# Two message-passing and expert layers on one core: four column groups, one product per edge column, transfers inside stages

## The chip, the cores and the metric

One NeuronCore of one Trainium2 chip runs one program of about 55,000 instructions. The metric is the device time of one execution in microseconds (us). The engines are TensorE (PE; its weight loads are listed apart as PEld), VectorE (DVE), ScalarE (ACT), GpSimd (POOL) and SyncE (SP); each has its own instruction queue, and DMAs are issued from the queues of SP, ACT and POOL.

## What is computed

The graph has 3125 nodes of 256 features and 50,000 edges (src uniform; dst = floor(3125 u^2), u uniform, sorted). Cut to what matters:

```python
for l in range(3):                       # graph convolutions
    h = (h * norm_src[:, None]) @ W[l]
    h = segment_sum(h[src], dst) * norm_dst[:, None] + b[l]   # relu after the first two
x = x + h                                # then a top-2-of-16 mixture of experts (256-512-256), layer norm
# second layer: graph attention with 4 heads of 64
e = exp(leaky_relu(el[src] + er[dst]));  w = e / segment_sum(e, src)[src]
heads = segment_sum(w[:, hd] * (h @ W)[dst], src)            # elu, added to x
# then a top-2-of-8 mixture of experts with gelu
```

## The kernel before

Nodes lie in 25 tiles (windows) of 128. The stages follow each other; each is a `Block`, and between two blocks all engines meet at a barrier.

**setup** (L198): SP loads the edges, x, all small weights and tables, and waits for the edges alone (L216), after all these issues. POOL makes constants.

**place_edges** (L530): an edge's bucket is (window of src, group of dst); with GROUP = 1152 there are 3 groups and 75 buckets. Each bucket gets whole chunks of 128 edges; EC = 480 chunks are provided for. DVE makes one mask per bucket (L602), PE counts, SP moves two rows of `col` (L669 to L671) that the ranks need, PE ranks the edges of a bucket (L703) and DVE picks them (L636). The edges lie in 400 columns of 125. For every column the loop at L646 makes a one-hot of the lane (L650, eight columns in one instruction), a one-hot of the chunk times dst's number in its group (L654), ACT scales the lane's one-hot by the row of src (L680), and PE adds two products, one for the number (`slot_a`, L713) and one for row times number (`slot_ab`, L715); a division gives the row (L658 to L665).

**count_edges** (L739) builds the matrix of edge counts: for each chunk PE multiplies a one-hot of rows by a one-hot of numbers (1152 wide, three products of 384, L798) into one of two PSUM regions of three banks, by the parity of the bucket. DVE makes the one-hots, rows for eight chunks at once (L773), numbers for one (L776), in buffers for 16 chunks. ACT waits for a bucket's last chunk, copies the region out (L821, L822) and clears it (L825); SP stores it. POOL reads each chunk's bucket from a table, waits until that bucket's region is cleared, and grants the chunk (L809); PE waits for the grant.

**degrees, convolutions** (L854, L915): the counts come back as blocks of 384 columns (SP, L979) and are multiplied with the messages (L1047).

**mixture** (L2006), twice: `prefetch` (L1391), a block of its own in which ACT issues the expert weights in transfers of 2 MB (8, then 4); then `moments`, `norm_dense` (its SP stores xn, L1263, and DVE waits for these after five tiles), `choose`, `sort_whole`, `experts`, `combine`.

**gat_sum** (L1783), the attention: in groups of eight chunks, POOL gathers 128 rows for each chunk (L1855) into buffers for four groups, DVE and ACT make the weights, PE sums (L1887). All EC chunks are gone through. An empty lane fetches the first row of its chunk's group.

Of the kernel before, what the change touches and what calls it, by code (L numbers as in the profile page):

```python
# [20 lines left out]
F32 = mybir.dt.float32  # L21
F16 = mybir.dt.float16
# [16 lines left out]
GROUPS, GROUP = 3, 1152  # L39
BUCKETS = TILES * GROUPS  # L40
EC = -(-((EDGES + BUCKETS * P) // P) // 32) * 32
BLOCK, BLOCKS = GROUP // 3, GROUPS * 3
# [3 lines left out]
REGION = 3 * 512  # L46
# [8 lines left out]
GW = HD + 2 * HEADS  # L55
assert EP * EM == EDGES and TILES % RING == 0 and EM % RING == 0 and PM % RING == 0
# [42 lines left out]
def run(eng, turns, per, body):  # L99

    with eng.Fori(0, turns - 1) as i:
        for r in range(per):
            body(i, r, 2 * per)
    for r in range(per):
        body(turns - 1, r, per - r)
# [18 lines left out]
def allocate(nc, ctx):  # L126
# [17 lines left out]
    k.block_at = sb("block_at", [P, BLOCKS])  # L144
    k.place = sb("place", [P, TILES, 3], F16)
    k.zero_h = sb("zero_h", [P, BLOCK + 4], F16)
# [51 lines left out]
def setup(k, x, src, dst, edge_src, edge_dst, jobs):  # L198
# [3 lines left out]
    with ctx:  # L202
        loaded, made, cleared = sem("loaded"), sem("made"), sem("cleared")
# [3 lines left out]
        def _(sp):  # L207
            sp.dma_start(edge_src, src.rearrange("(p m) -> p m", p=EP)).then_inc(loaded, 16)
            sp.dma_start(edge_dst, dst.rearrange("(p m) -> p m", p=EP)).then_inc(loaded, 16)
            sp.dma_start(k.x[:, 0:TILES - 1, :],  # L210
                         x[0:(TILES - 1) * P, :].rearrange("(t p) d -> p t d", p=P)).then_inc(k.x_loaded, 16)
            sp.wait_ge(cleared, 1)
            sp.dma_start(k.x[0:LAST, TILES - 1, :], x[(TILES - 1) * P:NODES, :]).then_inc(k.x_loaded, 16)
            for job in jobs:
                job(sp)
# [3 lines left out]
        def _(dve):  # L219
            dve.memset(k.x[:, TILES - 1, :], 0.0).then_inc(cleared, 1)  # L220
# [8 lines left out]
        def _(pool):  # L229
# [15 lines left out]
            link(pool.iota(k.block_at[:], pattern=[[P * TILES, BLOCKS]], base=0, channel_multiplier=0, **loose))  # L245
# [169 lines left out]
def sort_whole(k, s, batch):  # L415
# [8 lines left out]
    with ctx:  # L424
# [12 lines left out]
        block = ctx.enter_context(nc.Block())  # L437

# [63 lines left out]
class Slots:  # L502
# [6 lines left out]
    def __init__(self, k, ctx):  # L509
# [5 lines left out]
        self.row = sb("row", [P, EC], F16)  # L515
        self.owner = sb("owner", [1, EC], I32)
        self.bank = sb("bank", [1, EC], I32)
        self.ends = sb("ends", [1, BUCKETS], I32)
# [11 lines left out]
def place_edges(k, s):  # L530
# [10 lines left out]
    with ctx:  # L541
# [3 lines left out]
        lane_ready, laneb_ready, chunk_ready, used, placed = (  # L545
            sem(n) for n in ("lane_ready", "laneb_ready", "chunk_ready", "used", "placed"))
# [13 lines left out]
        int_a, int_b = edges(I32), edges(I32)  # L560
        win, part_b, dst_f, group, part_a = (edges() for _ in range(5))
# [6 lines left out]
        lane_hot, lane_b = wide([2, batch, P], F16)[0:EP], wide([2, batch, P], F16)[0:EP]  # L568
        chunks = wide([2, batch, EC], F16)[0:EP]
        assert at <= E0 * 2048  # L570
        small = sb("small", [P, 8])
# [9 lines left out]
        slot_a, slot_ab = ps[:, 6, 0:EC], ps[:, 7, 0:EC]  # L581
        turns = EM // (2 * batch)
        assert EM % (2 * batch) == 0
# [3 lines left out]
        def _(dve):  # L587
# [9 lines left out]
            link(dve.tensor_scalar(part_a, part_a, 1.0, None, ALU.add))  # L597
# [28 lines left out]
            link(dve.tensor_scalar(region[:], s.owner[:], 1, None, ALU.bitwise_and))  # L626
# [17 lines left out]
            shape = [EP, batch, P]  # L644
            number = k.iota_h[0:EP, 0:P].unsqueeze(1).to_broadcast(shape)
            with dve.Fori(0, turns) as i:  # L646
                for h in range(2):
# [1453 lines left out]
```

## Time and profile before

| | us |
|---|---|
| median of three runs (lowest to highest) | 3095.73 (3095.14 to 3096.07) |
| the profiled execution | 3096.22 |
| its span, first to last instruction | 3094.5 |
| PE busy | 2353.1 (76%) |
| DVE busy | 1738.4 (56%) |
| POOL busy | 831.5 (27%) |
| ACT busy | 785.0 (25%) |
| mean granted TensorE clock | 0.843 |

The rows come from one execution. Busy time is the union of an engine's instructions; durations of neighbours overlap, so the distance of their starts is what one costs. "<-" names what ended an idle time: an instruction of another engine, a DMA, PEq (PE's sequencer, at a barrier), or "issue", where nothing that the profile shows was waited for. PEclk is the granted share of 2.4 GHz, where the clock has two levels, 1.2 and 2.4 GHz.

### The profile page before, as it was taken

The page shows a single profiled execution, that of the slowest core. Times are in us where ns is not written, and L with a number is a line of the kernel's source. Part 1 is how long each engine was busy: PE and PEld are TensorE (multiplying, and loading weights), DVE is VectorE, ACT ScalarE, POOL GpSimd, SP SyncE. Part 2 cuts the span into 40 slices and gives each one's busy share as a digit, 9 for nine tenths or more (in the row PEclk, how much of TensorE's full clock was granted, in tenths as well). Part 3 has the DMA queues.
Part 4 walks back from the last instruction along what each step waited for, and adds up shares of the span by engine and source line. Part 5 has one row for each costly group of instructions (what it writes and reads, how often), then busy time and mean ns, then how long its engine had stood idle before and what let it go on. Part 6 is the DMA issues. An engine that isn't in the chain of part 4 may idle for free. (4 is left out here: it accounts for less than half of the span.)

```text
span 3094.5 us, 55297 instructions
## 1 busy us (share of the span) xinstructions
PE 2353.1 (76%) x14877; PEld 1842.4 (60%) x14878; DVE 1738.4 (56%) x4418; ACT 785.0 (25%) x2194; POOL 831.5 (27%) x845
## 2 busy tenths in 40 slices
PE   3898777757998999994459982487787877048994
PEld 1343444335887887884359961476676665047992
DVE  4999888774332332220653336567777765764334
ACT  0387555522111111000133332211111110133331
POOL 0000000013001001000033235277777773213216
PEclk8799999988999999997579985678888777558995
DMA  3000222223323333335212221011111137312224
GB/s 68 0 0 0 66 74 70 74 74 108 112 92 101 111 117 94 97 98 181 88 42 69 72 66 57 21 30 30 29 29 29 30 27 18 109 43 63 68 61 128
DMA packets 157534, 204.76 MB, mean 66 GB/s; under 512 B 46162, under 2 KB 117380, under 8 KB 157412
## 3 DMA queue, kind: packets, MB, share of 16 engines
q1 hardware_dynamic: 107156, 115.36, 12.1%
q0 software_dynamic: 31632, 62.59, 10.3%
q10 hardware_dynamic: 18624, 25.17, 2.4%
q8 instruction: 79, 1.29, 0.2%
q14 instruction: 43, 0.35, 0.0%
HBM read 139.28 MB, written 63.27 MB: 65 GB/s over the span
## 5 line engine op out<-in xcount | busy, mean ns | idle before, releaser
L1047 PE MATMUL ps<-big 128*128 128x256 bf16 (+1 forms) x5625 | 638.1, 274 | 18.7 <-DMA big<-convs_held 18.7
L1047 PEld LDWEIGHTS ps<-big 128*128 128x128 f16 x5625 | 551.9, 98 | 93.8 <-DMA big<-convs_held 19.5
L1855 POOL DMA_INDIRECT gat_sum_msg<-gat_table,gat_sum_idx x480 | 457.5, 953 | 222.8 <-issue 143.5
L1887 PE MATMUL ps<-big,gat_sum_hot 128*128 128x260 f32 x960 | 311.1, 480 | 112.4 <-DVE big L1943 112.3
L1887 PEld LDWEIGHTS ps<-big,gat_sum_hot 128*128 128x128 f32 x960 | 213.0, 239 | 188.5 <-DVE big L1943 153.4
L798 PE MATMUL ps<-big 128*128 128x384 f16 (+1 forms) x1440 | 262.6, 335 | 72.0 <-POOLq L809 49.1
L798 PEld LDWEIGHTS ps<-big 128*128 128x128 f16 x1440 | 141.3, 98 | 193.7 <-issue 118.4
L1943 DVE TENSOR_TENSOR big<-big,ps 128x260 f32 x480 | 204.0, 425 | 76.5 <-issue 38.7
L1604 PEld LDWEIGHTS ps<-moe_experts_x_t,moe_experts_w 128*128 128x128 f32 x1920 | 229.1, 196 | 4.9 <-issue 1.9
L1604 PE MATMUL ps<-moe_experts_x_t,moe_experts_w 128*128 128x128 f32 x1920 | 229.7, 279 | 1.1 <-DVE moe_experts_x_t L1557 1.1
L1615 PE MATMUL ps<-big,moe_experts_hid_t 128*128 x960 | 217.8, 380 | 3.3 <-ACT moe_experts_hid_t L1540 3.3
L776 DVE TENSOR_SCALAR big<-iota_h,slots_number 128x1152 f16<-128x1152 f16 x480 | 211.3, 516 | 0.0
L1519 POOL DMA_INDIRECT moe_experts_rows<-xn_table,moe_experts_idx x120 | 129.5, 1079 | 285.9 <-ACT moe_experts_idx L1545 248.9
L1540 ACT ACTIVATE moe_experts_hid_t<-ps,moe_b_t 128x128 f32<-128x128 f32 x480 | 136.8, 370 | 274.1 <-PE ps L1604 274.0
L1615 PEld LDWEIGHTS ps<-big,moe_experts_hid_t 128*128 128x128 f32 x960 | 177.7, 190 | 26.4 <-issue 4.7
L985 POOL DMA_INDIRECT big<-counts,alias_count_at x9 | 8.3, 917 | 668.9 <-issue 668.9
L993 POOL DMA_DIRECT2D pieces<-big x75 | 59.6, 959 | 444.9 <-DVE big L1126 426.5
L1561 DVE COPY moe_experts_w<-big 128x1024 f32 x124 | 86.1, 694 | 159.3 <-PE ps L1604 157.0
L1822 ACT COPY big<-ps 128x512 f32<-128x512 f32 x120 | 66.6, 587 | 410.9 <-PE ps L1870 410.7
L1879 PEld LDWEIGHTS ps<-big 128*128 128x128 f32 x960 | 145.5, 235 | 33.5 <-issue 30.6
L1178 DVE SCALAR_TENSOR_TENSOR convs_v<-ps,deg_in,conv_b 128x256 f32<-128x256 f32 x75 | 36.3, 484 | 220.0 <-PE ps L1047 218.4
L715 PE MATMUL ps<-big 125*128 125x480 f16 x400 | 147.6, 369 | 16.0 <-ACT big L680 16.0
(345 smaller groups left out, 3363.2 us busy)
## 6 DMA issues: line engine op xcount, KB each, us to landing
big<-counts SPq DMA_DIRECT2D x120, 480.0 KB, 4.4
counts<-big SPq DMA_DIRECT2D x75, 288.0 KB, 2.3
big<-in_L_ffn_w ACTq DMA_DIRECT2D x8, 2048.0 KB, 18.6
y_table<-moe_experts_y SPq DMA_DIRECT2D x120, 128.0 KB, 2.0
pieces<-big POOLq DMA_DIRECT2D x75, 192.0 KB, 2.6
big<-in_L_ffn_W ACTq DMA_DIRECT2D x4, 2048.0 KB, 17.2
gat_sum_msg<-gat_table,gat_sum_idx POOLq DMA_INDIRECT x480, 2.4
xn_table<-moe_gate_xn SPq DMA_DIRECT2D x50, 128.0 KB, 1.7
```

Of the source, the lines that this page charges most:

```text
L715: last = pe.matmul(slot_ab, lane_b[:, h, r, :], chunks[:, h, r, :], start=False, stop=False, skip_group_check=True)
L776: dve.tensor_scalar(numbers[:, h * batch + r, 0:GROUP], k.iota_h[:, 0:GROUP], s.number[:, bass.ds(i * (2 * batch) + (h * batch + r), 1)], ...
L798: last = pe.matmul(flat[:, bass.ds(here[n % batch] + j * 512, width)], rows[:, n // batch % 2, n % batch, :], numbers[:, n % (2 * batch), ...
L1047: last = pe.matmul(sums[u % 2][:, 0:width], adj[:, jj % 2, w, i * P:(i + 1) * P], part[:, n % 2, q, w, 0:width], start=(w == 0 and q == 0) ...
L1519: pool.indirect_dma_start(out=rows[:, r, :], out_offset=None, in_=xn_table[:, :], in_offset=bass.IndirectOffsetOnAxis(ap=idx[:, r:r + 1], ...
L1540: last = act.activation(hid_t[:, r % 2, f * P:(f + 1) * P], ps[:, 4 + r % 2, f * P:(f + 1) * P], func, bias=moe.b1_t[:, bass.ds(mine[r], 1 ...
L1604: last = pe.matmul(ps[:, 4 + r % 2, f * P:(f + 1) * P], w1[:, r % 2, h * FF + f * P:h * FF + (f + 1) * P], x_t[:, r % 2, h * P:(h + 1) * P ...
L1615: last = pe.matmul(ps[:, 6 + r % 2, 0:D], hid_t[:, r % 2, f * P:(f + 1) * P], w2[:, :, f * D:(f + 1) * D], start=(f == 0), stop=(f == KF - 1))
L1855: pool.indirect_dma_start(out=msg[:, g, c, :], out_offset=None, in_=table[:, :], in_offset=bass.IndirectOffsetOnAxis(ap=idx[:, g, c:c + 1] ...
L1879: last = pe.matmul(left[:, c * HEADS:(c + 1) * HEADS], hot_t[:, g % 2, c, :], rows[:, bass.ds(windows[c], 1), HD + HEADS:GW], start=True, ...
L1887: pe.matmul(sums[c], hot[:, g, c, :], val[:, g % 2, c, :], start=True, stop=True).then_inc(summed, 1)
L1943: dve.tensor_tensor(here, here, sums[c], ALU.add).then_inc(added, 1)
```

## The change

There are four groups of 800 columns, so 100 buckets, and EC becomes 496. The number of an edge in its group (plus 1024) is multiplied by a power of two that stands for its row, so that one product places both; the row is read back from the exponent, the number from the mantissa. The placing loop and the counting loop are written out instead of looped, and the one-hot of the lane (of the row) is made by one instruction for each column (chunk). count_edges has four regions of two banks and four staging buffers; POOL grants four chunks at a time, and SP, not ACT, reads where a bucket ends and tells ACT. The counts lie as rows of 3200 columns, and the extra rows are fetched in one gather instead of nine. setup issues the edges alone; x and the small loads are issued by SP at the start of place_edges. `prefetch` is gone: SP issues the first mixture's weights in moments (2), choose (2) and sort_whole (4), the second's in gat_sum (4). The core of the diff:

```diff
-GROUPS, GROUP = 3, 1152
+GROUPS, GROUP = 4, 800
+HALF = GROUP // 2
+REGIONS, REGION = 4, 2 * 512
-EC = -(-((EDGES + BUCKETS * P) // P) // 32) * 32
+EC = -(-((EDGES + BUCKETS * P) // P) // 16) * 16
...
 def place_edges(k, s, jobs):
...
-            link(dve.tensor_scalar(part_b, int_b, 1.0, None, ALU.add))
+            link(dve.tensor_scalar(power, int_b, 63.0, 8388608.0, ALU.add, ALU.mult))
...
-            link(dve.scalar_tensor_tensor(group, dst_f, float(2 * GROUP), group, ALU.is_ge, ALU.add))
+            for g in range(2, GROUPS):
+                link(dve.scalar_tensor_tensor(group, dst_f, float(g * GROUP), group, ALU.is_ge, ALU.add))
...
-            with dve.Fori(0, turns) as i:
-                for h in range(2):
-                    cols = bass.ds(i * (2 * batch) + h * batch, batch)
-                    dve.wait_ge(used, i * 2 + (h + 1))
-                    dve.tensor_tensor(lane_hot[:, h], number, lane[:, cols].unsqueeze(2).to_broadcast(shape),
+            for n in range(batches):
+                if n >= 2:
+                    dve.wait_ge(used, n - 1)
+                for r in range(batch):
+                    one = slice(n * batch + r, n * batch + r + 1)
+                    dve.tensor_scalar(lane_hot[:, n % 2, r, :], k.iota_h[0:EP, 0:P], lane[:, one], None,
                                       ALU.is_equal).then_inc(lane_ready, 1)
-                    for r in range(batch):
-                        one = bass.ds(i * (2 * batch) + (h * batch + r), 1)
-                        dve.tensor_scalar(chunks[:, h, r, :], k.iota_h[0:EP, 0:EC], chunk[:, one], part_a[:, one],
-                                          ALU.is_equal, ALU.mult).then_inc(chunk_ready, 1)
+                    dve.tensor_scalar(chunks[:, n % 2, r, :], k.iota_h[0:EP, 0:EC], chunk[:, one], part_a[:, one],
+                                      ALU.is_equal, ALU.mult).then_inc(chunk_ready, 1)
             dve.wait_ge(placed, 1)
...
-            link(dve.reciprocal(tmp, tmp))
-            link(dve.tensor_tensor(s.row[:], slot_ab, tmp, ALU.mult))
...
+            link(dve.tensor_copy(s.number[:], slot))
+            link(dve.tensor_scalar(low, bits, 23, None, ALU.logical_shift_right))
+            link(dve.tensor_scalar(number, low, -float(72), 0.0, ALU.add, ALU.max))
+            link(dve.tensor_scalar(s.row[:], number, -1.0, None, ALU.add))
+            link(dve.tensor_scalar(low, bits, 13, MANTISSA - 1, ALU.logical_shift_right, ALU.bitwise_and))
+            link(dve.tensor_copy(s.number[:], low))
+            link(dve.tensor_tensor(k.dst_slot[:], s.number[:], s.group_at[:], ALU.add))

         @block.sync
         def _(sp):
+            for job in jobs:
+                job(sp)
             sp.wait_ge(col_ready, 1)
...
+            for n in range(EM):
+                h, r = n // batch % 2, n % batch
+                pe.wait_ge(chunk_ready, n + 1)
+                pe.wait_ge(scaled, n + 1)
+                last = pe.matmul(slot, lane_p[:, h, r, :], chunks[:, h, r, :], start=False, stop=False, skip_group_check=True)
+                if r == batch - 1:
                     last.then_inc(used, 1)
...
 def count_edges(k, s, counts):
...
+            for n in range(EC):
+                if n >= 2 * batch and n % batch == 0:
+                    dve.wait_ge(built, n - batch)
+                dve.tensor_scalar(rows[:, n // batch % 2, n % batch, :], k.iota_h[:, 0:P], s.row[:, n:n + 1], None,
+                                  ALU.is_equal).then_inc(row_ready, 1)
+                dve.tensor_scalar(numbers[:, n % (2 * batch), 0:GROUP], k.iota_h[:, 0:GROUP], s.number[:, n:n + 1], None,
+                                  ALU.is_equal).then_inc(number_ready, 1)
+
+        @block.gpsimd
+        def _(pool):
+            for b in range(batches):
+                for need in chunk_values(k, pool, s.need, 2 * b, 2, 1, BUCKETS):
+                    pool.wait_ge(evacuated, need)
+                    pool.sem_inc(granted, 1)
...
-                for j in range(3):
-                    width = BLOCK + (j == 2)
+                if n % 4 == 0:
+                    pe.wait_ge(granted, n // 4 + 1)
+                for j in range(2):
+                    width = HALF + j
...
         @block.scalar
         def _(act):
             for b in range(BUCKETS):
...
+                act.wait_ge(full, b + 1)
+                if b >= STAGES:
+                    act.wait_ge(stored[b % STAGES], 16 * (b // STAGES))
...
+            for b in range(BUCKETS):
+                if b < BUCKETS - 1:
+                    sp.wait_ge(built, chunk_values(k, sp, s.ends, b, 1, 1, EC)[0])
+                else:
+                    sp.wait_ge(built, EC)
+                sp.sem_inc(full, 1)
+                if b:
+                    store(b - 1)
...
-def prefetch(k, name, jobs):
...
+def load_beside(block, jobs):
+
+    @block.sync
+    def _(sp):
+        for job in jobs:
+            job(sp)
...
-    prefetch(k, moe.name + "_weights", loads)
-    moments(k, moe.name + "_ln", k.x)
+    moments(k, moe.name + "_ln", k.x, loads=loads[0:2])
...
-        choose(k, moe, softmax_first, key[:], node[:], valid[:])
+        choose(k, moe, softmax_first, key[:], node[:], valid[:], loads[2:4])
...
-            sort_whole(k, s, 5)
+            sort_whole(k, s, 5, loads[4:])
...
-                [lambda eng, w=w: load_experts(k, eng, moe0, w, 0, E0) for w in range(2)])
+                [lambda sp, w=w, g=g: load_experts(k, sp, moe0, w, g, g + 4) for g in range(0, E0, 4) for w in range(2)])
...
-        gat_sum(k, gat_table, gat_rows, acc, k.big[:, E1 * 2048:E1 * 2048 + TILES * D])
+        gat_sum(k, gat_table, gat_rows, acc, k.big[:, E1 * 2048:E1 * 2048 + TILES * D],
+                [lambda sp, w=w: load_experts(k, sp, moe1, w, 0, E1) for w in range(2)])
```

## Rows read from the trace of the kernel before

**Rows 1.** Windows: busy us (instructions) of PE, PEld, DVE, ACT, POOL; clock, DMA, GB/s.

```profile
116.00:303.00 187.00, 168.35 (x802) 78.40 (x802) 183.58 (x452) 152.40 (x425) 0.00 (x0) 0.98 0.00 0
...
310.00:651.00 341.00, 264.72 (x1446) 142.00 (x1446) 279.40 (x542) 171.21 (x226) 0.00 (x0) 0.96 0.21 66
```

**Rows 2.** Timeline, setup: start, us, engine, line, what, count [idle before <-releaser].

```profile
1.64 0.42 SPq L210 DMA_DIRECT2D x_sb<-in_x  x1
...
27.16 3.07 SPq L1385 DMA_DIRECT2D moe_b_sb<-in_L_ffn_b  x1
...
5.21 0.18 POOL L247 IOTA place<- 128x25 f16 x1
...
30.84 0.37 DVE L589 TENSOR_SCALAR big<-big 125x400 int32<-125x400 int32 x1 [29.16 <-PEq L202]
```

**Rows 3.** Groups by line: busy, mean ns of one | idle before, releaser.

```profile
L602 DVE TENSOR_SCALAR big<-big 125x400 f16<-125x400 f16 x75 | 13.1, 278 | 0.0
...
L636 DVE COPY_PREDICATED big<-big,ps 125x400 f32<-125x400 uint16 x75 | 42.0, 601 | 6.3 <-PE ps L703 5.8
```

**Rows 4.** Timeline of DVE, stretches of the first sort, place_edges and count_edges.

```profile
1561.24 0.52 DVE L454 TENSOR_SCALAR moe_sort_chunks<-iota_h,moe_chunk 128x64 f16<-128x64 f16 x3
...
201.03 1.31 DVE L650 TENSOR_TENSOR big<-iota_h,big 125x1024 f16<-125x1024 f16 x1
...
202.16 2.70 DVE L654 TENSOR_SCALAR big<-iota_h,big 125x480 f16<-125x480 f16 x8
...
402.68 3.52 DVE L776 TENSOR_SCALAR big<-iota_h,slots_number 128x1152 f16<-128x1152 f16 x8
```

**Rows 5.** Timeline of DVE: end of the placing loop, count_edges' start and end.

```profile
302.46 0.66 DVE L658 COPY slots_number<-ps 128x480 f32<-128x480 f32 x1 [2.60 <-PE ps L719]
...
309.98 0.07 DVE L768 MEMSET big<- 128x16 f16 x1 [0.64 <-PEq L541]
...
650.72 1.40 DVE L1223 BATCH_NORM_STATS2 ln_stats<-x_sb 128x6 f32<-128x256 f32 x4 [7.67 <-PEq L749]
```

**Rows 6.** Waits in count_edges (310 to 648): us in total, times, longest.

```profile
DVE big L773 <- PE ps L798: 53.7, 46, 4.5
...
PE ps L798 <- POOLq L809: 49.1, 48, 2.2
```

**Rows 7.** ACT: its timeline in count_edges, and a group by line.

```profile
334.81 1.11 ACT L821 CAST big<-ps 128x1152 uint16<-128x1152 f32 x1
...
337.13 1.11 ACT L821 CAST big<-ps 128x1152 uint16<-128x1152 f32 x1
...
L1822 ACT COPY big<-ps 128x512 f32<-128x512 f32 x120 | 66.6, 587 | 410.9 <-PE ps L1870 410.7
```

**Rows 8.** Timeline of PE in count_edges.

```profile
435.51 4.21 PE L798 MATMUL ps<-big 128*128 128x384 f16 x24 [1.24 <-POOLq L809]
...
440.22 0.99 PE L798 MATMUL ps<-big 128*128 128x384 f16 x5 [0.50 <-issue]
```

**Rows 9.** ACT's weight issues on the timeline, and the moments' group by line.

```profile
1431.72 37.71 ACTq L1369 DMA_DIRECT2D big<-in_L_ffn_w  x8
...
L1223 DVE BATCH_NORM_STATS2 moe_ln_stats<-x_sb 128x6 f32<-128x256 f32 x50 | 16.5, 411 | 56.2 <-PEq L1394 56.2
```

**Rows 10.** Windows: the weight loads, the moments, choose and sort of the first mixture.

```profile
1431.00:1470.00 39.00, 0.00 (x0) 0.00 (x0) 0.11 (x1) 0.00 (x0) 0.00 (x0) 0.53 1.00 342
...
1470.00:1482.00 12.00, 0.00 (x0) 0.00 (x0) 10.60 (x53) 0.23 (x1) 0.00 (x0) 0.50 0.90 287
...
1512.00:1580.00 68.00, 10.30 (x117) 7.93 (x117) 57.95 (x267) 17.37 (x53) 13.14 (x11) 0.50 0.00 1
```

**Rows 11.** gat_sum: POOL's group by line, and windows amid and near the end.

```profile
L1855 POOL DMA_INDIRECT gat_sum_msg<-gat_table,gat_sum_idx x480 | 457.5, 953 | 222.8 <-issue 143.5 <-ACT gat_sum_idx L1815 79.3
...
2200.00:2285.00 85.00, 66.50 (x322) 54.45 (x323) 60.94 (x167) 11.26 (x33) 64.29 (x68) 0.83 0.15 29
...
2530.00:2615.00 85.00, 60.44 (x257) 49.17 (x256) 45.59 (x115) 8.42 (x23) 47.65 (x50) 0.71 0.86 22
```

More of the change, by code:

```diff
@@ L45 @@
 PIECES = 3
-REGION = 3 * 512
 HW = D + 4
@@ L412, in owners, with sort_whole @@
     return values
-def sort_whole(k, s, batch):
+def sort_whole(k, s, batch, loads):
     nc = k.nc
@@ L437, in sort_whole @@
         block = ctx.enter_context(nc.Block())
+        load_beside(block, loads)
         @block.vector
@@ L749, in count_edges @@
     with ctx:
[L750 to L752 removed]
+        row_ready, number_ready, built, full, copied, staged, evacuated, granted = (
+            sem(n) for n in ("row_ready", "number_ready", "built", "full", "copied", "staged", "evacuated", "granted"))
+        STAGES = 4
+        stored = [sem(f"stored{j}") for j in range(STAGES)]
         batch, W = 8, GROUP + 4
@@ L813, in _ @@
             for b in range(BUCKETS):
-                here = ps[:, 3 * ((b + 1) % 2):3 * ((b + 1) % 2) + 3, :]
-                if b < BUCKETS - 1:
-                    act.wait_ge(built, chunk_values(k, act, s.ends, b, 1, 1, EC)[0] + 2 * batch)
-                else:
-                    act.wait_ge(built, EC + 2 * batch)
-                if b >= 2:
-                    act.wait_ge(stored[b % 2], 16 * (b // 2))
-                act.copy(stage[:, b % 2, :].rearrange("p (j d) -> p j d", d=BLOCK), here[:, :, 0:BLOCK]).then_inc(staged, 1)
@@ L823, in _, with store @@
                 act.wait_ge(staged, b + 1)
                 act.wait_ge(copied, b + 1)
-                act.copy(here[:, :, 0:BLOCK + 1],
-                         k.zero_h[:, 0:BLOCK + 1].unsqueeze(1).to_broadcast([P, 3, BLOCK + 1])).then_inc(evacuated, 1)
+                act.copy(here[:, :, 0:HALF + 1],
+                         k.zero_h[:, 0:HALF + 1].unsqueeze(1).to_broadcast([P, 2, HALF + 1])).then_inc(evacuated, 1)
         @block.sync
         def _(sp):
-            for b in range(BUCKETS):
+            def store(b):
@@ L1200, in _, with moments @@
         pool.wait_ge(added, 1)
-def moments(k, name, src, loaded=None, row=None):
+def moments(k, name, src, loaded=None, row=None, loads=()):
     nc = k.nc
@@ L1215, in moments @@
             add_row(k, block, sem, *row)
+        load_beside(block, loads)
         @block.vector
@@ L1388, with choose @@
 SMALL_LOADS = 64
-def prefetch(k, name, jobs):
-    ctx, sem, sb = phase(k, name)
-    with ctx:
-        block = ctx.enter_context(k.nc.Block())
-        @block.scalar
-        def _(act):
-            for job in jobs:
-                job(act)
-def choose(k, moe, softmax_first, key, node, valid):
+def load_beside(block, jobs):
[3 more added lines that the diff above has]
+            job(sp)
+def choose(k, moe, softmax_first, key, node, valid, loads):
     nc = k.nc
@@ L1417, in choose @@
         wide = [P, TILES, e]
+        load_beside(block, loads)
         @block.gpsimd
@@ L1780, in _, with gat_sum @@
                 dve.tensor_copy(w_all[:, half, HD:HD + 8], ps[:, 2, half * 8:half * 8 + 8]).then_inc(done, 1)
-def gat_sum(k, table, rows, acc, room):
+def gat_sum(k, table, rows, acc, room, loads):
     nc, ps = k.nc, k.ps
@@ L1807, in gat_sum @@
         sums = [ps[:, 3 + c % 4, 0:W] for c in range(G)]
+        load_beside(block, loads)
         @block.scalar
```

226 lines of the change are left out of this document (92 added, 134 removed).

## The prediction

> **What bounds the kernel now.** No single engine bounds it: the program is a row of stages, each closed by a barrier of all engines, so I read it stage by stage. First the busy time of each engine by stage. In the stage that puts the edges into chunks of 128 (place_edges' last loop) VectorE (DVE) is busy 183.58 of 187 us and TensorE (PE) 168.35; in count_edges DVE is busy 279.40 of 341, PE 264.72, and the granted clock is 0.96 of full, so nearly always at 2.4 GHz [rows 1]. So DVE leads both, and in count_edges some 60 us are lost to something else. Then the timelines at the barriers: where an engine's idle time ends with another's sequencer (PEq) it stood at a barrier. Last, for every line that the change touches, the cadence of its instructions (start to start, not their duration, since they overlap). I sum against the profiled execution: 3096.2 us, span 3094.5; the median of the runs is 0.5 lower.
>
> **Setup.** DVE's first edge instruction starts at 30.84, after 29.16 us of idle: SyncE (SP) issues x, the weights and the small tables before its closing wait, and its last issue ends at 30.23 [rows 2]. GpSimd (POOL) is done at 5.4. After the change SP issues only the two edge loads (at 0.9 and 1.3 us); the barrier then waits for POOL, whose iotas get some 0.5 us shorter, and costs the 0.6 us that it costs now: start at about 5.6. **-25.2** (-23.5 if the 400 KB land no earlier than with x behind them). The 19 other issues move, all, to SP's queue in place_edges, ahead of the transfer of two rows that the ranks wait for. They take 30.23 - 1.64 = 28.6 us and end near 34.5; the two rows are ready 25.6 + 5.4 us after 5.6, near 36.6. Hidden, with 2 us to spare; should it fail, it costs what it overruns.
>
> **Head and ranks of place_edges.** 75 buckets become 100. One more comparison costs 0.6, 25 masks more (L602: 13.1 us for 75) 4.4, PE's lag behind them, the wider owner products and one more copy 0.9, an estimate from instructions 496 wide instead of 480: **+5.9**. L636 picks a bucket's ranks, 42.0 busy and 6.3 idle for 75, so 0.644 each [rows 3]; 25 more: **+16.1** (+13.5 if the handshake with PE tightens to DVE's 0.54).
>
> **The placing loop.** PE loses one of two products per column of edges (0.21 us each by its 802 [rows 1]), but DVE sets the pace: a batch of eight takes 3.65 us from L650 to L650, which is 1.13 for L650 and eight L654 at 0.315. The change replaces L650, one wide comparison for eight columns, by eight narrow ones (128 wide). The trace has no such instruction; its nearest rows are L454 (64 wide, same kind, one operand by pointer: three in 0.52, the last lasting 0.23, so 0.146 each) and L776 (1152 wide: eight in 3.52, the last 0.51, so 0.430) [rows 4]. Between them 1088 elements cost 0.284, so a cadence is 0.129 + n/3830 us. 128 wide: 0.163 (bounds 0.146, and 0.175 of L602 at 400). L654 at 496 instead of 480: 0.319. A column costs 0.482 against 0.456; 400 columns 192.7, and 1.6 until the last product is in, against 186.0 from 116.50 to 302.46: **+8.3**. So dropping the product gives nothing, and the stage gets longer. ScalarE (ACT), 152.40 busy for 400 columns, 0.38 each, stays under. Behind the loop [rows 5] the reciprocal (3.2) goes; seven instructions of 0.45 to 0.69 make 3.6 instead of 6.9: **-3.3**.
>
> **count_edges.** DVE's own work now: 1.14 (L773, of L650's shape) + 8 x 0.430 = 4.58 per batch of eight chunks, 274.6 for 60. It takes 333 from 309.98 until it goes idle 7.67 us before 650.72 [rows 5]: 58 us of stalls. The waits say which: DVE on PE (L773) 53.7, PE on POOL's grant (L809) 49.1 [rows 6]. A bucket's PSUM region is one of two, and ACT takes 2.32 us from one evacuation to the next (334.81 to 337.13), while the third bucket of a window has three chunks, 1.7 us. After: DVE needs 0.163 + (0.129 + 800/3830 = 0.338) = 0.501 a chunk, 248.5 us for 496. Four regions: ACT's two long instructions lose 352 elements each; L1822 (512 wide, 0.587) against L821 (1152, 1.116) gives 0.83 ns an element, so 2.32 - 0.58 = 1.74 a bucket [rows 7], 7.0 us for a window's four, against 18 chunks x 0.501 = 9.0. I counted the inputs' chunks: 9, 4, 3, 2 in a usual window (10, 4, 3 before), 441 filled of 496 (429 of 480). With these, ACT ends the fourth bucket 7.2 us after the first was full, before the next first one (9.0), and a region is asked for again four buckets later: no wait. PE: a batch of 24 products takes 4.71 start to start (435.51 to 440.22) [rows 8]; eight fewer take a third of the 4.21 off: 3.3, under 4.0. SP now also reads a bucket's end, waits and tells ACT, ahead of its store; behind that wait stand one store and the next signal, against ACT's 1.74: hidden. POOL's load and two waits per eight chunks are lighter than its eight now. The end (last product, ACT, store, barrier) costs an estimated 4.6 instead of 7.67, as PE no longer trails DVE by a batch. 248.5 + 4.6 = 253.1 against 340.5: **-87.4**.
>
> **Expert weights.** Before both mixtures DVE stands at the barrier of the block in which ACT issues the weights, 56.2 us together; the first eight issues alone take 37.71 [rows 9]. Both blocks go: with their own barriers 38.0 and 15.4. In the first mixture two of eight transfers (4 MB) are issued in the moments, two in choose, four in the sort. At 342 GB/s they need 12.3, 12.3 and 24.6 us; the moments last 12, choose and sort 68 together, with the DMA engines idle [rows 10]: covered. Only the first pair reaches into norm_dense, whose SP stores then wait behind it, and DVE behind them after five tiles: +2 (0 to 13). **-36.0**. In the second the 8 MB go beside the start of gat_sum: **-15.4**, the gathers there late by some us, but POOL has slack from its four buffers: +1 (0 to 10).
>
> **gat_sum.** 480 gathers become 496. POOL is the bound: 0.953 and a gap of 0.30 each, 68 in 85 us. In the empty chunks at the end all lanes fetch one row, and the transfers' share is 0.86 instead of 0.15: 50 in 85 us, 1.7 each [rows 11]. 12 more at 1.25 and 4 more empty at 1.68: **+21.7**. The convolutions, 760 us, read the same 768-byte pieces at another stride and stay bound by PE: 0.
>
> **Sum.** -25.2 + 5.9 + 16.1 + 8.3 - 3.3 - 87.4 - 36.0 - 15.4 + 21.7 + 1 = -114.3. 3096.2 - 114.3 = 2981.9; as the median lies, 2981.5.
>
> **Rivals.**
> (1) The clock. PE's products fill 800/2400 = 0.333 of 0.501 us per chunk, two thirds, in short pieces. In gat_sum, where PE also works in bursts, the granted clock is 0.83 [rows 11]; in count_edges now 0.96 with PE some 70% filled. At 1.2 GHz a batch needs 5.3 + 0.5 us against DVE's 4.0. Half the time low would make PE's mean 4.55: 62 x 0.54 = +33; a quarter low is absorbed by the 8 to 16 chunks built ahead. About +20 in between: 3002. The Trainium skill (TensorE: Matmul & The Clock Gate, A second HAM failure mode: psum-queue depth-cycling) speaks for this: a stream that moves through PSUM banks and idles briefly between its products had its clock go back and forth and lost throughput. The trace of count_edges, at 0.96, does not agree so far. 10%.
> (2) Grants still late. POOL grants four chunks at once, for the last one's bucket; if half of today's 58 us stays, 3011. For: L809 is the wait of now. Against: the fourth bucket back is evacuated 2 us before it is needed. 10%.
> (3) The placing and counting instructions are cheaper unrolled than in loops (their 0.129 would hold register work): 1792 x 0.015 = -27, 2955. Against: L602, unrolled, fits the same line. 6%.
> (4) Slower than before: unrolled streams of hundreds of instructions feed DVE more slowly than loops. DVE gets 800 + 992 such instructions; from 114/1792 = 64 ns more each the gain is gone; at 100 ns the time is 3161. The longest like stream here, L602, runs at 0.175 without it. The Trainium skill (Runtime: NRT & Kernel Launch, Instruction fetch mechanics) says that code is fetched in order ahead of its use, mostly hidden; L602's 0.175 agrees. 3%.
> (5) Moved transfers collide (norm_dense, gat_sum, the two rows): up to +23, 3005. 5%. The forecast itself: 66%.
>
> **Range.** The cadence's bounds on 896 narrow instructions give -15 to +11, setup +2, ranks -3, clock, grants and collisions up to some +38: 2962 to 3020, which leaves out (3), (4) and the ends of (1) and (2). This kernel can be told from no change from about 0.2% on. Faster 0.96, same 0.01, slower 0.03.
>
> **What would show it.** Right: DVE's first edge instruction at 5.6; L654's successor 0.48 a column and the stage longer; the chunk's two comparisons 0.50 apart, no wait on POOL in the listing, count_edges near 253; DVE's idle before the moments near 1 us; 62 groups of gathers, the last seven slow. Wrong: PE waits in count_edges or a granted clock under 0.9; DVE waits on SP in norm_dense beyond 4 us; cadences off the line 0.129 + n/3830.

## The result and the profile after

The changed kernel takes 2974.72 us (median of four, 2974.32 to 2976.52) against 3095.9 for the kernel before on the same chip (3095.14 to 3097.96): a ratio of 0.9609, interval 0.9592 to 0.9625, 3.9% faster. The forecast was 2981.5 us, the range 2962 to 3020. The profiled execution took 2974.3 us with a span of 2972.6, 121.9 less than the span before, where the sum said 114.3.

First the stages. Each begins with the first instruction of DVE in it, so the times below are differences of two starts on DVE's timeline in the two profiled executions (only the convolutions end with the end of DVE's last instruction in them).

| stage | before | after | change | forecast |
|---|---|---|---|---|
| setup, to DVE's first edge instruction | 30.8 | 6.5 | -24.4 | -25.2 |
| place_edges: head, to the first pick | 34.9 | 41.3 | +6.5 | +5.9 |
| place_edges: picks and conversion | 50.8 | 66.4 | +15.6 | +16.1 |
| place_edges: placing loop | 186.0 | 193.6 | +7.6 | +8.3 |
| place_edges: behind the loop | 7.5 | 4.2 | -3.3 | -3.3 |
| count_edges | 340.7 | 252.3 | -88.5 | -87.4 |
| convolutions | 760.9 | 757.9 | -3.0 | 0 |
| from their end to the first mixture's moments | 39.6 | 1.4 | -38.1 | -38.0 |
| its moments and norm_dense | 43.25 | 43.27 | 0 | +2 |
| gat_sum | 644.9 | 668.6 | +23.7 | +22.7 |
| gat_finish and what follows, to the second moments | 60.6 | 45.3 | -15.3 | -15.4 |
| all others | 894.5 | 891.8 | -2.7 | 0 |

The page of the changed kernel, busy times:

```profile
PE 2301.2 (77%) x14159; PEld 1762.9 (59%) x14160; DVE 1746.1 (59%) x5311; ACT 795.2 (27%) x2253; POOL 840.3 (28%) x851
```

The windows of the changed kernel, columns as in [rows 1]: the placing loop, count_edges, and a stretch amid and one near the end of gat_sum.

```profile
115.00:305.00 190.00, 147.06 (x395) 37.85 (x395) 190.00 (x790) 158.51 (x395) 0.00 (x0) 0.98 0.00 1
312.00:564.00 252.00, 213.01 (x1000) 96.06 (x1000) 248.15 (x993) 168.40 (x300) 0.00 (x0) 0.99 0.23 83
...
2100.00:2185.00 85.00, 63.28 (x338) 49.78 (x336) 62.73 (x169) 12.34 (x36) 64.57 (x68) 0.92 0.16 30
2430.00:2515.00 85.00, 66.36 (x248) 52.80 (x247) 47.38 (x120) 7.28 (x20) 41.01 (x43) 0.65 0.80 20
```

Both edge loops now show DVE busy from end to end: 190.00 of 190 and 248.15 of 252 us, where count_edges had 279.40 of 341 before. The granted clock in count_edges is 0.99, so rival (1) did not come. The last line has the slow end of gat_sum, as [rows 11] has it; but its 43 gathers aren't spread over its 85 us, since POOL starts the last gather at 2489.84, 60 us into the window.

DVE's timeline of the changed kernel, at the start of place_edges, in the placing loop and around the end of count_edges:

```profile
6.47 0.37 DVE L594 TENSOR_SCALAR big<-big 125x400 int32<-125x400 int32 x1 [4.80 <-PEq L212]
...
123.83 0.24 DVE L656 TENSOR_SCALAR big<-iota_h,big 125x128 f16<-125x128 f16 x1
123.99 0.40 DVE L658 TENSOR_SCALAR big<-iota_h,big 125x496 f16<-125x496 f16 x1
124.31 0.24 DVE L656 TENSOR_SCALAR big<-iota_h,big 125x128 f16<-125x128 f16 x1
...
307.76 0.67 DVE L663 COPY slots_number<-ps 128x496 f32<-128x496 f32 x1 [0.88 <-PE ps L719]
...
559.07 0.24 DVE L770 TENSOR_SCALAR big<-iota_h,slots_row 128x128 f16<-128x128 f16 x1
559.23 0.41 DVE L772 TENSOR_SCALAR big<-iota_h,slots_number 128x800 f16<-128x800 f16 x1
559.57 0.24 DVE L770 TENSOR_SCALAR big<-iota_h,slots_row 128x128 f16<-128x128 f16 x1
...
564.27 1.08 DVE L1224 BATCH_NORM_STATS2 ln_stats<-x_sb 128x6 f32<-128x256 f32 x3 [4.12 <-PEq L748]
```

The starts give the cadences that the prediction took from the line 0.129 + n/3830: the narrow instruction 0.16 (123.99 - 123.83; forecast 0.163), a column 0.48 (124.31 - 123.83; forecast 0.482), and a chunk 0.50 (559.57 - 559.07; forecast 0.501). The durations, 0.24 and 0.40, add up to more than the 0.48 from start to start: the instructions overlap, and a sum of durations would have forecast 0.64 a column.

The waits of the changed kernel from 312 to 564 us (us in all, times, longest):

```profile
ACT big L813 <- SPq L832: 77.7, 39, 23.7
PE ps L800 <- DVE big L770: 23.0, 44, 0.7
PE ps L800 <- DVE big L772: 11.8, 15, 0.9
```

DVE's 53.7 us on PE and PE's 49.1 us on POOL's grants [rows 6] are gone; what remains is PE and ACT waiting for work, which costs nothing while DVE is busy throughout. ACT takes 1.73 us from one bucket to the next where they queue (forecast 1.74 [rows 7]), as its timeline shows:

```profile
399.67 0.82 ACT L813 CAST big<-ps 128x800 uint16<-128x800 f32 x1
...
401.40 0.82 ACT L813 CAST big<-ps 128x800 uint16<-128x800 f32 x1
```

And the groups by line that answer to [rows 3, 9, 11]:

```profile
L643 DVE COPY_PREDICATED big<-big,ps 125x400 f32<-125x400 uint16 x100 | 54.7, 598 | 9.5 <-PE ps L708 9.5
...
L1224 DVE BATCH_NORM_STATS2 moe_ln_stats<-x_sb 128x6 f32<-128x256 f32 x50 | 16.5, 409 | 2.7 <-PEq L197 2.7
...
L1852 POOL DMA_INDIRECT gat_sum_msg<-gat_table,gat_sum_idx x496 | 473.9, 955 | 229.2 <-issue 148.5
```

54.7 + 9.5 for 100 picks is 0.642 each (forecast 0.644), and DVE's idle time ahead of the mixtures' moments fell from 56.2 to 2.7 us. So most terms of the sum came out near their size; the misses are small, and they are taken up behind the experiments.

### The profile page after: what moved, and what is told of

Same layout as the page of the kernel before. It is cut to its first block and busy times, and to the rows that moved or that the text cites. A ratio compares the mean times of both kernels' runs of the same rounds, so it can differ in the third digit from the quotient of the medians.

```text
span 2972.6 us, 51662 instructions
## 1 busy us (share of the span) xinstructions
PE 2301.2 (77%) x14159; PEld 1762.9 (59%) x14160; DVE 1746.1 (59%) x5311; ACT 795.2 (27%) x2253; POOL 840.3 (28%) x851
## 3 DMA queue, kind: packets, MB, share of 16 engines
q1 hardware_dynamic: 171660, 138.93, 15.3%
## 5 line engine op out<-in xcount | busy, mean ns | idle before, releaser
L1047 PEld LDWEIGHTS ps<-big 128*128 128x128 f16 x5625 | 550.8, 98 | 93.1 <-DMA big<-convs_held 19.5
L1852 POOL DMA_INDIRECT gat_sum_msg<-gat_table,gat_sum_idx x496 | 473.9, 955 | 229.2 <-issue 148.5
L1886 PE MATMUL ps<-big,gat_sum_hot 128*128 128x260 f32 x992 | 320.0, 476 | 127.7 <-DVE big L1942 127.4
L1942 DVE TENSOR_TENSOR big<-big,ps 128x260 f32 x496 | 210.8, 425 | 72.3 <-issue 37.9
L800 PE MATMUL ps<-big 128*128 128x400 f16 x992 | 210.4, 338 | 35.9 <-DVE big L770 23.0
L772 DVE TENSOR_SCALAR big<-iota_h,slots_number 128x800 f16<-128x800 f16 x496 | 206.2, 416 | 0.0
L686 ACT ACTIVATE big<-big 125x128 bf16<-125x128 f16 x400 | 160.6, 402 | 138.7 <-DVE big L656 106.8
L800 PEld LDWEIGHTS ps<-big 128*128 128x128 f16 x992 | 95.1, 96 | 151.4 <-issue 105.5
L716 PE MATMUL ps<-big 125*128 125x496 f16 x400 | 149.0, 375 | 45.9 <-ACT big L686 10.7
```

What stands on the lines that cost most here:

```text
L686: act.activation(lane_p[:, n % 2, r, :], lane_hot[:, n % 2, r, :], ACT.Copy, scale=power[:, n * batch + r:n * batch + r + 1].bitcast(F32)) ...
L716: last = pe.matmul(slot, lane_p[:, h, r, :], chunks[:, h, r, :], start=False, stop=False, skip_group_check=True)
L772: dve.tensor_scalar(numbers[:, n % (2 * batch), 0:GROUP], k.iota_h[:, 0:GROUP], s.number[:, n:n + 1], None, ALU.is_equal).then_inc(number_ ...
L800: last = pe.matmul(flat[:, bass.ds(here[n % batch] + j * 512, width)], rows[:, n // batch % 2, n % batch, :], numbers[:, n % (2 * batch), ...
L1047: last = pe.matmul(sums[u % 2][:, 0:width], adj[:, jj % 2, w, i * P:(i + 1) * P], part[:, n % 2, q, w, 0:width], start=(w == 0 and q == 0) ...
L1852: pool.indirect_dma_start(out=msg[:, g, c, :], out_offset=None, in_=table[:, :], in_offset=bass.IndirectOffsetOnAxis(ap=idx[:, g, c:c + 1] ...
```

## The experiments

Each starts from the changed kernel. Medians are of 4 runs (5 for the last version below); the kernel before took 3096 to 3099 us beside them, so stages are compared in the profiles and not by a us or two of the medians.

**A second product in the placing loop.** The prediction said that dropping a product gives nothing; here the second product is put back.

```diff
+                pe.matmul(ps[:, 5, 0:EC], lane_p[:, h, r, :], chunks[:, h, r, :], start=(n == 0), stop=(n == EM - 1),
+                          skip_group_check=True)
                 last = pe.matmul(slot, lane_p[:, h, r, :], chunks[:, h, r, :], start=False, stop=False, skip_group_check=True)
```

> The changed kernel, with a second product for every column of edges in the placing loop, as before the change (into an unused PSUM bank; its sum is read by nobody). Theory: DVE sets the pace at 0.481 us a column, and PE's two products need 0.42 (496/2400 = 0.207 each), so the loop stays at 193.6 us and the time at 2974.7, within 2 us. Rival: the dropped product was worth something, since PE hands buffers back later; then the loop gets 8 us (0.02 a column) to 40 us (0.1 a column) longer, 2983 to 3015.

2977.65 us (ratio 0.9610, 0.9594 to 0.9626); place_edges took 305.1 us against 305.5. PE's products went from 395 to 791 in the same 190 us:

```profile
115.00:305.00 190.00, 190.00 (x791) 53.65 (x790) 190.00 (x791) 158.42 (x396) 0.00 (x0) 0.99 0.00 1
```

A second product is free, so the dropped one was. What the new encoding buys in time is the shorter end of the stage alone.

**One-hots eight at a time.**

```diff
-                    dve.tensor_scalar(lane_hot[:, n % 2, r, :], k.iota_h[0:EP, 0:P], lane[:, one], None,
-                                      ALU.is_equal).then_inc(lane_ready, 1)
+                dve.tensor_tensor(lane_hot[:, n % 2], k.iota_h[0:EP, 0:P].unsqueeze(1).to_broadcast(shape),
+                                  lane[:, n * batch:(n + 1) * batch].unsqueeze(2).to_broadcast(shape),
+                                  ALU.is_equal).then_inc(lane_ready, 1)
...
-                dve.tensor_scalar(rows[:, n // batch % 2, n % batch, :], k.iota_h[:, 0:P], s.row[:, n:n + 1], None,
-                                  ALU.is_equal).then_inc(row_ready, 1)
+                if n % batch == 0:
+                    dve.tensor_tensor(rows[:, n // batch % 2], k.iota_h[:, 0:P].unsqueeze(1).to_broadcast(shape),
+                                      s.row[:, n:n + batch].unsqueeze(2).to_broadcast(shape), ALU.is_equal).then_inc(row_ready, 1)
```

> The changed kernel with the lane's and the row's one-hots made eight at a time again, by one instruction of 1024 elements, but still unrolled. Theory: cost is the sum of DVE's cadences. 1.13/8 = 0.141 in place of 0.163 for each: the placing loop goes from 0.481 to 0.460 a column, 8 us less; count_edges from 0.500 to 0.480 a chunk, 10 us less; 2957 in all. Rival A: in count_edges PE, busy 213 of 252 us now, trails a batch and becomes the bound; then only the placing loop gains, 2966. Rival B: unrolled instructions alone were what made the stages as they are, and the form of the one-hot nothing: 2975.

2958.56 us (0.9547, 0.9531 to 0.9563). place_edges fell by 8.1 us to 297.4, count_edges by 10.0 to 242.3. DVE's timeline, once in each loop:

```profile
199.66 1.21 DVE L655 TENSOR_TENSOR big<-iota_h,big 125x1024 f16<-125x1024 f16 x1
200.80 2.63 DVE L660 TENSOR_SCALAR big<-iota_h,big 125x496 f16<-125x496 f16 x8
203.35 1.21 DVE L655 TENSOR_TENSOR big<-iota_h,big 125x1024 f16<-125x1024 f16 x1
...
400.26 1.21 DVE L774 TENSOR_TENSOR big<-iota_h,slots_row 128x1024 f16<-128x1024 f16 x1
401.39 2.78 DVE L777 TENSOR_SCALAR big<-iota_h,slots_number 128x800 f16<-128x800 f16 x8
404.09 1.21 DVE L774 TENSOR_TENSOR big<-iota_h,slots_row 128x1024 f16<-128x1024 f16 x1
```

Eight columns take 3.69 us (0.461 each), eight chunks 3.83 (0.479). The cadences add up, DVE is the bound of both loops, and the changed kernel's narrow one-hots cost it 18 us.

**Two regions, and then single grants alone.** With two regions four chunks can span three buckets, so this run also needs a grant for each chunk; a second run has only that.

```diff
-REGIONS, REGION = 4, 2 * 512
+REGIONS, REGION = 2, 2 * 512
...
-                for need in chunk_values(k, pool, s.need, 2 * b, 2, 1, BUCKETS):
+                for need in chunk_values(k, pool, s.owner, batch * b, batch, 1, BUCKETS):
...
-                if n % 4 == 0:
-                    pe.wait_ge(granted, n // 4 + 1)
+                pe.wait_ge(granted, n + 1)
```

> The changed kernel with two PSUM regions instead of four in count_edges (groups of 800 columns kept), and a grant for each chunk, as before the change, since four chunks can now span three buckets. Theory: the gain of count_edges lies in the regions. With two, a window's chain of PE and ACT is 3.7 us for nine chunks, then for each later bucket a wait for ACT's 1.74 us and the signals: some 10.8 us a window against 9.0, 45 us more in 25 windows, PE waits on POOL's grants again, 3020. Rival: the narrower groups alone took the stalls away, because PE and ACT have less to do for each bucket; then count_edges stays within 5 us of 252, 2975 to 2980.

> The changed kernel with four regions kept, but a grant by GpSimd for each chunk instead of for four, as in the run with two regions; it tells which of that run's two edits cost its 80 us in count_edges. Theory: the regions cost it all; GpSimd's eight waits take some 3.5 us for eight chunks against DVE's 4.0, so count_edges stays at 252, 2975. Rival: the finer grants cost a part, since GpSimd's waits then set the pace of PE; count_edges 260 or longer, 2983 or more.

Two regions: 3057.21 us (0.9864, 0.9848 to 0.9881), count_edges 332.7, 80.5 more. Single grants with four regions: 2976.49 us (0.9605, 0.9591 to 0.9620), count_edges 252.2. First the waits with two regions, then with four and single grants:

```profile
DVE big L770 <- PE ps L799: 76.1, 45, 4.3
PE ps L799 <- POOLq L780: 71.2, 56, 2.4
```

```profile
PE ps L799 <- POOLq L780: 5.2, 9, 0.8
```

And the window of the stage, in the same order:

```profile
312.00:644.00 332.00, 229.44 (x996) 106.16 (x996) 252.68 (x994) 168.31 (x300) 0.00 (x0) 0.86 0.17 62
```

```profile
312.00:564.00 252.00, 213.28 (x1000) 95.93 (x1000) 248.14 (x993) 168.49 (x300) 0.00 (x0) 0.99 0.23 83
```

The number of regions is worth it all, the grain of the grants nothing. DVE's work is the same 248 to 253 us in both; the rest of the 332 is waiting. With two regions the stage is nearly as long as before the change (340.7), though each bucket is narrower. My 45 us were too few: by the starts of ACT's copies a window takes 12.3 us, where I had 10.8, and 9.0 with four regions, as I had. I had reckoned PE at full clock, and the granted clock here is 0.86 against 0.99. The miss goes along with the clock, as two stretches of 12 us amid the stage show:

```profile
385.00:397.00 12.00, 8.50 (x34) 4.04 (x34) 8.02 (x33) 5.24 (x11) 0.00 (x0) 0.72 0.13 47
445.00:457.00 12.00, 8.11 (x41) 3.76 (x40) 11.06 (x45) 7.34 (x15) 0.00 (x0) 1.00 0.22 78
```

At 0.72 DVE makes 33 one-hots in the stretch, at 1.00 it makes 45. Whether the low clock makes the windows long or the longer waits lower the clock was not tried.

**The transfers back where they were.** x and the small loads in setup, the expert weights in blocks of their own on ACT's queue.

```diff
+            for job in jobs:
+                job(sp)
             sp.wait_ge(loaded, 32)
...
+    prefetch(k, moe.name + "_weights", loads)
+    loads = []
     moments(k, moe.name + "_ln", k.x, loads=loads[0:2])
```

> The changed kernel with its transfers where they were: x and the small loads issued in setup ahead of its closing wait, the expert weights of both mixtures in blocks of their own on ACT's queue. Theory: the moves gained their whole block and cost next to nothing elsewhere: setup +24.4 us, first mixture +38, second +15, and only 1 us back in gat_sum: 3051. Rival: in their new places the transfers slow what runs beside them (norm_dense's stores, the gathers of gat_sum) by 10 us or more; then that much comes back and the time is 3041 or less.

3054.22 us (0.9857, 0.9840 to 0.9873), 79.5 more. The start of DVE's edge work on the timeline, and the moments' group by line with its idle time ahead:

```profile
31.51 0.37 DVE L597 TENSOR_SCALAR big<-big 125x400 int32<-125x400 int32 x1 [29.83 <-PEq L212]
```

```profile
L1227 DVE BATCH_NORM_STATS2 moe_ln_stats<-x_sb 128x6 f32<-128x256 f32 x50 | 16.5, 409 | 53.1 <-PEq L1398 53.1
```

That is 25.0 at the start and 50.4 ahead of the moments (the changed kernel has 6.47 and 2.7). norm_dense (31.45 against 31.12 us) and gat_sum (668.9 against 668.6) don't get shorter when no weights travel beside them. place_edges, without x and the small loads in it, takes 305.2 us against 305.5. So the moved transfers cost nothing that can be seen where they are now.

**Own rows for empty lanes.** The slow end of gat_sum stood in the forecast as it was, and whether the common row or something else makes it slow was open.

```diff
+            link(dve.tensor_scalar(away, k.place[:, 0, 1:2], 6.0, None, ALU.mult))
+            link(dve.tensor_scalar(past_all, s.row[:], -1.0, None, ALU.is_equal))
+            link(dve.scalar_tensor_tensor(s.group_at[:], past_all, away, s.group_at[:], ALU.mult, ALU.add))
             link(dve.tensor_tensor(k.dst_slot[:], s.number[:], s.group_at[:], ALU.add))
```

> The changed kernel, with one difference: a lane that holds no edge fetches, in gat_sum, a row of its own in its group (six times its partition's number) instead of the group's first row; what it fetches is not used, as before. Three instructions more at the end of place_edges, +1.3 us. Theory: the last groups of gat_sum are slow because all 128 lanes of an empty chunk read one row (issues there lag, and DVE waits 130 us in all for gathers); with rows of their own they keep POOL's 10.07 us for eight gathers up to the end. The last of 62 groups is then issued at 1859 + 62 x 10.07 = 2483 instead of 2491 and used some 12 us later instead of 35: gat_sum about 28 us shorter, 2948. Rival: the tail is slow for another reason (PE at a low clock, all sums into one window); then nothing but +1.3: 2976.

2953.37 us (0.9538, 0.9522 to 0.9554). gat_sum fell from 668.6 to 645.2 us, place_edges rose by 1.1. A stretch in which both kernels issue 40 gathers for empty chunks, first with the common row (the changed kernel), then with own rows:

```profile
2420.00:2470.00 50.00, 37.06 (x157) 29.91 (x155) 27.33 (x72) 5.68 (x16) 37.65 (x40) 0.70 0.89 22
```

```profile
2420.00:2470.00 50.00, 44.85 (x202) 36.80 (x203) 38.38 (x104) 6.96 (x20) 37.85 (x40) 0.76 0.15 29
```

The DMA issues of the same stretch (issues, median us from issue to landing), in the same order:

```profile
gat_sum_msg<-gat_table,gat_sum_idx POOLq DMA_INDIRECT x40, 13.3
```

```profile
gat_sum_msg<-gat_table,gat_sum_idx POOLq DMA_INDIRECT x40, 2.5
```

The transfers' share is 0.15 instead of 0.89, and a gather lands after 2.5 us instead of 13.3. DVE's wait for gathers in the stage fell from 130.1 to 102.6 us:

```profile
DVE gat_sum_logit L1925 <- DMA gat_sum_msg<-gat_table,gat_sum_idx: 102.6, 59, 9.2
```

So it is the one row that all 128 lanes fetch. The gain is 23.4 us, against 28 expected: 8 us because the last group of gathers is issued earlier, 15 because the stage ends 21 us after the last gather's start instead of 37. I had expected 12 instead of 35.

**Three banks for the ranks.**

```diff
-        ranks = [ps[0:EP, 1 + j, 0:EM] for j in range(2)]
+        ranks = [ps[0:EP, j, 0:EM] for j in (1, 2, 7)]
...
-                if b >= 2:
-                    pe.wait_ge(picked, b - 1)
+                if b >= 3:
+                    pe.wait_ge(picked, b - 2)
```

> The changed kernel with three PSUM banks instead of two for the ranks in place_edges. Theory: a bucket costs 0.644 us because DVE waits 0.20 us for PE after every second pick, PE being at 1.2 GHz and each bank handed back late; with a third bank the 100 buckets cost DVE's own start-to-start time of 0.50 to 0.54 each: 10 to 14 us less, 2963. Rival: PE alone needs 0.64 us for a product at 1.2 GHz with its wait; then 0, 2975.

2959.81 us (0.9561, 0.9545 to 0.9577), place_edges 289.4 us, 16.1 less. The group from 47 to 97 us:

```profile
L643 DVE COPY_PREDICATED big<-big,ps 125x400 f32<-125x400 uint16 x100 | 48.6, 587 | 0.0
```

The 9.5 us of idle time are gone, and the 100 picks take 48.6 us, less than the 54.7 busy before: start to start 0.48 instead of 0.64. A pick lasts nearly the same (587 ns against 598). The changed kernel's timeline, two picks a line:

```profile
47.79 1.08 DVE L643 COPY_PREDICATED big<-big,ps 125x400 f32<-125x400 uint16 x2
49.07 1.09 DVE L643 COPY_PREDICATED big<-big,ps 125x400 f32<-125x400 uint16 x2 [0.20 <-PE ps L708]
```

Every second pick waits 0.20 us for PE, and it also loses the overlap of some 0.11 with the pick before it, which the listing of idle times doesn't show. So the "busy" 0.54 was no floor.

**Lane one-hots on GpSimd.**

```diff
+        @block.gpsimd
+        def _(pool):
...
+                for r in range(batch):
+                    one = slice(n * batch + r, n * batch + r + 1)
+                    made = pool.tensor_scalar(lane_hot[:, n % 2, r, :], k.iota_h[0:EP, 0:P], lane[:, one], None,
+                                              ALU.is_equal)
+                made.then_inc(lane_ready, 1)
```

> The changed kernel with the one-hots of the lane in the placing loop made by GpSimd instead of DVE (same 400 instructions of 128 elements, same buffers). GpSimd's like-sized instructions in setup take 0.25 to 0.29 us. Theory: DVE's two instructions a column are the bound; with one of them (0.319) left, ACT's 0.396 a column bounds the loop, 160 instead of 193.6 us: 2941. Rival: DVE and GpSimd keep each other from SBUF while they run; then a column costs at best the sum of the two, 0.319 + 0.3, the loop 248 us and the time 3029. The Trainium skill (SBUF, State Buffer, the section on which ports engines share) speaks for the rival: VectorE's faster modes and GpSimd hold one pair of ports for a whole instruction each, and the other waits. No row of the trace has the two beside each other in this loop.

3039.61 us (0.9818, 0.9802 to 0.9835); place_edges 369.7 us, 64.2 more. Near the rival's time, but not by its mechanism. The groups from 120 to 350 us, most of the loop:

```profile
L679 POOL TENSOR_SCALAR big<-iota_h,big 125x128 f16<-125x128 f16 x362 | 230.7, 658 | 0.0
L728 PE MATMUL ps<-big 125*128 125x496 f16 x363 | 134.8, 499 | 96.1 <-DVE big L657 96.1
L657 DVE TENSOR_SCALAR big<-iota_h,big 125x496 f16<-125x496 f16 x360 | 130.4, 431 | 99.5 <-PE ps L728 99.5
```

GpSimd is never idle and spends 230.7/362 = 0.637 us a column; it is the bound by itself. By its single records from 150 to 156 us its starts lie 0.58 us apart where DVE is idle and 0.65 to 0.69 beside DVE's instructions; DVE's own lie 0.32 to 0.37 apart there, against 0.32 in the changed kernel. The Trainium skill (SBUF — State Buffer, section Who interferes with whom) says that a VectorE instruction in a two-port mode and a GpSimd instruction block each other, the second for the whole of the first. No run shows in which mode this comparison runs. The trace shows less than such a block: both are slowed, DVE by up to 0.05 and GpSimd by up to 0.12 us an instruction, and 0.58 of the 0.64 us is GpSimd's own.

**The placing loop as a loop.**

```diff
-            for n in range(batches):
+            with dve.Fori(0, batches // 2) as i:
...
-                    one = slice(n * batch + r, n * batch + r + 1)
+                        one = bass.ds(i * (2 * batch) + (h * batch + r), 1)
```

> The changed kernel with DVE's placing loop written as a hardware loop with register offsets again, as before the change, the same narrow instructions inside. Theory: an unrolled and a looped instruction cost the same, as the engine's own time hides what the sequencer does: 0.481 us a column, 2975 within 2. Rival A: instructions in loops are dearer by some 15 ns each (800 x 0.015 = +12, 2987). Rival B: unrolled streams feed the engine more slowly, and the loop gains: below 2970.

2975.15 us (0.9611, 0.9595 to 0.9627), place_edges 305.3 us against 305.5, and the starts are the same 0.48 apart:

```profile
200.03 0.24 DVE L656 TENSOR_SCALAR big<-iota_h,big 125x128 f16<-125x128 f16 x1
200.19 0.39 DVE L658 TENSOR_SCALAR big<-iota_h,big 125x496 f16<-125x496 f16 x1
200.51 0.23 DVE L656 TENSOR_SCALAR big<-iota_h,big 125x128 f16<-125x128 f16 x1
```

Writing DVE's placing loop out neither gains nor loses: rivals (3) and (4) both fall for it. The counting loop was not looped again; its cadence of 0.50 is the forecast one.

**The three gains together.** The diffs of the one-hots, the rank banks and the empty lanes in one kernel.

> The changed kernel with the three edits that gained together: one-hots made eight at a time (place_edges 8 us less, count_edges 10 less), three PSUM banks for the ranks (16 less), and a row of its own for each empty lane of gat_sum (23 less, 1 more in place_edges). Theory: they lie in four different stages and add up: 2974.7 - 8 - 10 - 16 - 23 + 1 = 2919, within 3 us. Rival: place_edges' two edits share the wait for PE, so that one of them gives back what it won: 2927 or more.

2920.84 us (median of 5, 2920.03 to 2920.98) against 3098.16: 0.9427 (0.9414 to 0.9440), so 5.7% faster than before and 1.8% faster than the change. place_edges took 282.8 us (-22.7), count_edges 242.3 (-10.0), gat_sum 645.7 (-22.9). They add up, and no rival's loss shows.

## Why the prediction held, and where it missed

**count_edges**, nearly three quarters of the net gain: right in size (-88.5 for -87.4) and in reason. Before, PE waited for a cleared region and DVE for PE; with four regions neither does, and the stage takes what DVE's own cadences need. The run with two regions puts 80 us on the regions. The narrower comparisons (0.338 for 0.430 us) alone hardly shorten a stage that waits: with two regions it takes 332.7 us for 340.7. That SP, not ACT, now reads where a bucket ends was not tried by itself.

**The placing loop**: right that dropping a product gives nothing (second product: 0 us) and that the narrow one-hots make the loop longer (batched again: 8 us less). The line through two rows of other stages, 64 and 1152 wide, gave the 128-wide and the 800-wide cadence within 0.003 us.

**Moved transfers**: the gains in setup and from both blocks came as forecast, with two small misses. First, **setup** was sized 0.8 us too large. The step said that the barrier waits for POOL; POOL's last iota ends at 4.87 us, DVE starts at 6.47. The two edge loads move data until 5.6 us, as the DMA row of the first 7 us shows (40 equal slices, GB/s):

```profile
GB/s 0 0 0 0 0 0 0 0 0 0 46 55 55 9 82 101 91 128 137 128 119 119 128 128 110 137 128 137 101 137 128 82 0 0 0 0 0 0 0 0
```

The last slice with traffic is the 32nd, behind POOL's end, so it is the loads that the barrier now waits for (read from this row, not tried). The step took them to be in by then. Second, **the +2 us for norm_dense** did not come (43.27 against 43.25 us for moments and norm_dense): the step had DVE wait longer for SP's stores, and this wait make the stage longer. DVE's waits in norm_dense, before and after:

```profile
DVE moe_gate_xn L1283 <- PE ps L1320: 7.2, 10, 0.8
DVE moe_gate_xn L1283 <- SPq L1266: 6.8, 5, 2.2
```

```profile
DVE moe_gate_xn L1284 <- SPq L1267: 10.2, 4, 3.4
DVE moe_gate_xn L1284 <- PE ps L1321: 4.3, 7, 0.8
```

What is added to the waits for SP is gone from those for PE, and norm_dense takes 31.12 us both times. The prediction's sign of being wrong, waits for SP beyond 4 us, could not tell: the kernel before has 6.8.

**gat_sum**: +23.7 against +22.7, but divided otherwise. The step gave 21.7 to the 16 more chunks and 1 to transfers beside the gathers; with the transfers gone gat_sum is as long (668.9), so all of it belongs to the chunks. The 1.68 us for an empty chunk was a misreading: the window from 2530 to 2615 goes on for 18 us behind the last gather, as POOL's timeline before the change shows (the first and the last gather of the last group):

```profile
2588.20 0.95 POOL L1855 DMA_INDIRECT gat_sum_msg<-gat_table,gat_sum_idx  x1 [5.71 <-ACT gat_sum_idx L1815]
...
2597.05 0.95 POOL L1855 DMA_INDIRECT gat_sum_msg<-gat_table,gat_sum_idx  x1 [0.30 <-issue]
```

POOL issues eight gathers in some 10.05 us for empty chunks as for others, 1.26 each, and waits long only ahead of the last group (5.71 us before, 6.82 after); what is slow is the landing. The two more groups make 20.1 us of the 23.7; the rest, 3.6, is spread over small pieces. So the size came near with a wrong price for the empty chunks, which is luck.

**The convolutions and the rest** gave 5.7 us for which the sum had nothing. The convolutions with what follows up to the first mixture's moments took 759.3 us in the changed kernel's profile and 760.7 to 762.8 in those of the other runs that leave them as they are, so most of the 3.0 us is the difference between two executions. The other 2.7 lie in pieces of under 2 us; they were not tested.

**The clock**, rival (1), was given 10%: at 0.99 the trace of count_edges speaks against it. The Trainium skill (TensorE: Matmul & The Clock Gate, A second HAM failure mode: psum-queue depth-cycling) warned of a clock that goes back and forth; the trace does not agree for a PE that is busy 213 of 252 us, while the run with two regions, with PE busy 229 of 332 us, had 0.86.

## What to carry to other kernels

Take the cost of a back-to-back instruction from the distance of starts and not from its duration, and draw a line through two widths of it anywhere in the trace; it forecasts a width that the trace doesn't have. If two engines of a chain wait for each other and neither is busy throughout, look at how many buffers lie between them before making any of the work smaller: two more PSUM regions were worth 80 us here, one more bank for the ranks 16, and a product less on an engine with slack nothing. Give lanes that fetch nothing of use addresses of their own.

## What the runs showed of the hardware that was not expected

Gathers whose 128 lanes all fetch one row keep the DMA engines busy for 0.89 of a stretch in which 40 gathers of different rows take 0.15, and land after 13.3 instead of 2.5 us; rows of their own for the empty lanes (55 of 496 chunks are empty) made gat_sum 23 us shorter. GpSimd needs 0.58 us from start to start for a comparison of 128 elements with a pointer operand, against DVE's 0.16. And a wait costs more than the idle time listed for it, as the overlap with the instruction before is lost too: taking away 9.5 us of idle time gained 16.
